# One place earlier for the scores in TensorE's order, and the canvas sum behind the second centring on VectorE (windowed attention on 9x9 images, eight Trainium2 cores)

## The chip, the cores and the metric

The kernel runs on the 8 cores of one Trainium2 chip. Each core takes 1,024 of the 8,192 images and works alone; no core waits for another. The metric is the device time of the slowest core in microseconds, and a timing is the median of several runs.

## What is computed

```python
x = x + conv_ref(group_norm(x))          # x: (8192, 9, 9, 64) float32

# group_norm: 32 groups of 2 channels over the 81 pixels of an image
# conv_ref:
qkv  = x @ w_qkv.T                        # per pixel, 4 heads of 16
win  = 16 windows of 3x3 pixels, stride 2 # overlapping
attn = softmax(q @ k.T / 4 + bias)        # 9x9 per window and head
out  = attn @ v
canvas[window pixels] += out              # overlapping windows are summed
h1 = layernorm(canvas @ w1.T + b1) * g + b   # 32 features
y  = gelu(h1) @ w2.T + b2
```

All tensors and all products are float32.

## The kernel before, in words

A core works through `NSTEP` = 64 steps of 16 images. Every engine runs one program of its own, in the order in which it is written, with semaphores between the engines. All engines have the same outer loop, `iteration(t)`, and each stage of a step s runs at its own lag: statistics and centring of step t, the Q/K/V products of step t-1 (`LAG_PROJ`), scores and softmax of step t-2 (`LAG_SCORE`), turning of the weights of step t-3 (`LAG_TURN`), attention times V (`attend`) of steps t-3 and t-4, the canvas of step t-5 (`LAG_PUT`), the hidden layer of step t-6 (`LAG_HID`), the output of step t-8. Most stages are done in two halves, j = 0 and j = 1, of 8 images each.

TensorE's iteration has four quarters r = 0 to 3. In each it turns a quarter of the weights (`turn_w`, L761) and ends with a quarter of `attend` (L775). Between them stand, in quarters 0 and 2, `scores` (L744), `turn_x` (L702), `project_v` (L726), and in quarter 0 also `hidden` (L798); in quarters 1 and 3 `project_qk` (L712), `output` (L823), and then `variance` (L805) or `spread_rstd` (L812). The attend at the end of quarter 3 is the first of its step, and reads `turned`, half 0.

VectorE's iteration is: `shift` half 0 (L599 adds the bias to the scores, L602 takes the maxima, L609 subtracts them), statistics and centring of half 0 (L569 to L591), `add_y` 0 (L653), `pixel_var` (L638), `invert` 0 (L616, L619), `shift` 1, statistics and centring of half 1, `add_y` 1, `invert` 1, `scale_hid` (L645), `sum_canvas` (L628, three additions).

ScalarE copies results out of PSUM (`copy_v` L433, `copy_k` L443, `copy_q` L422, `copy_w` L456, `copy_av` L463, `copy_hid` L473), computes the exponentials (L449), and every second iteration two GELUs (L487) with a table load before them and one behind. Its queue also issues the three loads of x (L480), between `copy_w` 3 and the exponential of half 1. GpSimd raises variances to -1/2 (L329, L369), normalises (L339), weighs (L355) and adds the bias of the output (`add_b2`, L387).

The DMAs that matter here are issued by the SP queue, in this order per iteration: `put_o` (L268), `get_v` (L249, 8 transfers), `get_o` (L275, loads the canvas), `place_w` half 0 (L259, 4 transfers, flat to turned), `put_v` (L233), `place_w` half 1, `store` (L225).

Waits that a moved step brings with it: `scores(s, j)` waits for the other half's `moved` (L599 is done with the PSUM bank that both halves share), and for `copy_q` and `copy_k` of its own half. `project_v(s, 0)` waits for `copy_k` of half 1 of the step before, since both use one PSUM bank. `project_qk(s, 0)` waits for `copy_v` of half 0. `hidden` waits for `canvas_summed`, `sum_canvas` for the landing of `get_o`, and `store` for `y_added` of both halves:

```python
for u in range(2):
    sp.wait_ge(y_added[u], s + 1)
```

Of the kernel before, what the change touches and what calls it, by code (L numbers as in the profile page):

```python
# [7 lines left out]
def build_windowed_attention(nc, x, wqk, wv, bias_tab, w1_rows, b1, ln_g, ln_b, w2_rows, b2, consts, out):  # L8
# [52 lines left out]
    with ctx:  # L61
# [143 lines left out]
        def runs(s):  # L205
            return 0 <= s < NSTEP

        def leaving(t):

            return [s for s in range(NSTEP) if t == s + LAG_OUT - (s >= NSTEP - 2)]  # L210
# [331 lines left out]
        def _(dve):  # L542
# [46 lines left out]
            def centre(s, j):  # L589
                after(dve, x_normed[j], s)  # L590
                nc.vector.tensor_tensor(view(xc[j], 0, P, 0, (PX, PAIRS), (1, PX)), view(ps, 0, P, XT, (PX, PAIRS), (1, PX)),  # L591
                                        view(gn_ag, 0, P, 8 * j, (2, PAIRS), (0, PX)), ALU.subtract).then_inc(x_centred[j], 1)
# [28 lines left out]
            def sum_canvas(s):  # L621


                dve.wait_ge(o_in[s % 2], landed(s))

                def add(to, start, *dims):
                    sums = view(canvas[s % 2], 0, P, to, *dims)
                    return nc.vector.tensor_tensor(sums, sums, view(canvas[s % 2], 0, P, start, *dims), ALU.add)  # L628

                add(1, 2 * KJ, (KI, 3), (GRID, 8 * GRID), (1, GRID - 1)).then_inc(columns_summed, 1)  # L630

                add(2 * KJ + GRID + GRID - 1, 2 * KI + 2 * KJ + GRID - 1, (WINS, 8), (GRID, GRID - 1))
                dve.wait_ge(columns_summed, s + 1)
                add(GRID, 2 * KI, (KJ, 2), (WINS, 8), (1, WINS - GRID)).then_inc(canvas_summed, 1)
# [21 lines left out]
            def iteration(t):  # L656
                if t == LAG_SCORE:
                    set_up()
                if runs(t - LAG_SCORE):
                    shift(t - LAG_SCORE, 0)  # L660
                if runs(t):
                    group_stats(t, 0)
                if runs(t):
                    group_var(t, 0)
                    centre(t, 0)
                for s in leaving(t)[:1]:
                    add_y(s, 0)
                if runs(t - LAG_HID):
                    pixel_var(t - LAG_HID)
                if runs(t - LAG_SCORE):  # L670
                    invert(t - LAG_SCORE, 0)
                    shift(t - LAG_SCORE, 1)
                if runs(t):
                    group_stats(t, 1)
                    group_var(t, 1)
                    centre(t, 1)
                for s in leaving(t)[:1]:
                    add_y(s, 1)
                if runs(t - LAG_SCORE):
                    invert(t - LAG_SCORE, 1)  # L680
                for s in leaving(t)[1:]:
                    add_y(s, 0)
                    add_y(s, 1)
                if runs(t - LAG_HID):
                    scale_hid(t - LAG_HID)
                if runs(t - LAG_PUT):
                    sum_canvas(t - LAG_PUT)

            whole(iteration)

        @block.tensor
        def _(pe):
# [143 lines left out]
            def iteration(t):  # L836
                for r in range(4):
                    j = r // 2
                    keep_awake(FILLING, t, YB)
                    if runs(t - LAG_TURN):  # L840
                        turn_w(t - LAG_TURN, r)
                    if r % 2 == 0:
                        if runs(t - LAG_SCORE):
                            scores(t - LAG_SCORE, j)
                        if runs(t):
                            turn_x(t, j)
                        if runs(t - LAG_PROJ):
                            project_v(t - LAG_PROJ, j)
                        if r == 0 and runs(t - LAG_HID):
                            keep_awake(BEFORE_HIDDEN, t - NSTEP, XT)  # L850
                            hidden(t - LAG_HID)
                    else:
                        if runs(t - LAG_PROJ):
                            project_qk(t - LAG_PROJ, j)
                        for s in leaving(t)[:1]:
                            output(s, j)
                        if r == 1 and runs(t - LAG_HID):
                            variance(t - LAG_HID)
                        for s in leaving(t)[1:] if r == 3 else []:
                            output(s, 0)  # L860
                            output(s, 1)
                        if r == 3 and runs(t - LAG_HID):
                            keep_awake(BEFORE_SPREAD, t - NSTEP, XT)
                            spread_rstd(t - LAG_HID)
                    late = t - LAG_TURN - (r < ATTEND)
                    if runs(late):
                        keep_awake(BEFORE_ATTEND, t - NSTEP, XT)
                        attend(late, (r - ATTEND) % 4)
# [75 lines left out]
```

## Time and profile before

| | |
|---|---|
| time before | 1159.04 us, median of 3 runs (1155.49 to 1159.21) |
| the profiled execution | 1154.39 us; spans of its cores 1140.5 to 1152.1 us |
| granted TensorE clock, by core | 0.987 to 0.995 of full speed |
| TensorE busy (slowest core) | 1042.8 us, 91% of the span |
| VectorE busy | 963.3 us, 84% |
| GpSimd busy | 886.2 us, 77% |
| ScalarE busy | 866.5 us, 75% |

The span is the time from a core's first instruction to its last in the profiled execution. Busy times are sums over the whole span; no engine is busy all the time, and issuing a DMA does not count as busy.

### The profile page before, as it was taken

The numbers are of one execution on the slowest core, as the hardware profiler recorded it, in microseconds if no ns is written. First come the engines' busy times: TensorE is split into PE (matmuls) and PEld (weight loads), VectorE is DVE, ScalarE is ACT, GpSimd is POOL, SyncE is SP. The second block draws the span as 40 slices with busy tenths as digits, with TensorE's granted clock in tenths as the row PEclk, the third lists the DMA queues.
The fourth block names the chain that finished last, engine by engine and source line by source line (L and its number), as shares of the span: only waits on it lengthen the run. The fifth ranks groups of instructions, "written<-read, shape, count | busy, mean of one in ns | idle before, by whom it ended". The sixth has DMA issues, their size and how long they took to land.

```text
span 1152.0 us, 54421 instructions; the slowest of 8 cores (1140.5 to 1152.1 us)
## 1 busy us (share of the span) xinstructions
PE 1042.8 (91%) x21790; PEld 876.6 (76%) x21790; DVE 963.3 (84%) x2891; ACT 866.5 (75%) x1726; POOL 886.2 (77%) x1163
## 2 busy tenths in 40 slices
PE   8988988999999999999898999899999999999977
PEld 7777877777877777777777777777778777777765
DVE  6988888888889888988888888888988988888732
ACT  4877787787788887778777778778778887877730
POOL 4768778778877877887877887887787787788632
PEclk9999999999999999999999999999999999999997
DMA  3577677778778777877777877777877777786662
GB/s 83 133 178 199 177 190 202 192 193 208 204 198 203 196 195 203 204 198 188 210 178 197 209 192 183 212 197 193 211 194 194 206 203 195 194 213 181 183 165 78
DMA packets 278509, 216.96 MB, mean 188 GB/s; under 512 B 107506, under 2 KB 242162, under 8 KB 278260
## 3 DMA queue, kind: packets, MB, share of 16 engines
q1 hardware_dynamic: 193012, 192.25, 63.1%
q10 hardware_dynamic: 85248, 21.24, 8.4%
q8 instruction: 174, 2.85, 1.1%
q14 instruction: 75, 0.61, 0.2%
HBM read 93.07 MB, written 82.58 MB: 152 GB/s over the span
## 4 chain that ended last, share of the span: by engine, by line
PE 41%; DVE 21%; issue 11%; SPq 10%; ACT 8%; DMA 4%; ACTq 3%; POOL 0%; DVEq 0%
PE ps L775 7%; PE ps L761 6%; PE ps L712 6%; PE ps L744 6%; DVE prob L609 5%; PE ps L823 5%; SPq L249 4%; ACTq L480 3%; PE ps L798 3%; DMA turned<-flat 3%; DVE canvas L628 3%; SPq L259 3%; PE ps L726 3%; PE ps L805 2%; DVE top L602 2%
## 5 line engine op out<-in xcount | busy, mean ns | idle before, releaser
L355 POOL TENSOR_TENSOR wgt<-prob,total 128x144 f32<-128x144 f32 x512 | 254.0, 527 | 4.4 <-DVE total L619 4.4
L443 ACT ACTIVATE kmask<-ps 32x360 f32<-32x360 f32 x512 | 236.2, 461 | 15.7 <-PE ps L712 11.2
L775 PE MATMUL ps<-turned,vd 128*32 128x72 f32 x8192 | 198.7, 236 | 38.1 <-DMA turned<-flat 36.0
L775 PEld LDWEIGHTS ps<-turned,vd 128*32 128x32 f32 x8192 | 161.6, 147 | 63.9 <-DMA turned<-flat 44.8
L609 DVE TENSOR_TENSOR prob<-score,top 128x288 f32<-128x288 f32 x256 | 186.0, 766 | 4.4
L712 PE MATMUL ps<-xn,wqk_s 128*128 128x360 f32 x512 | 178.4, 471 | 8.4 <-ACT vnat L433 8.0
L329 POOL TENSOR_TENSOR gn_rstd<-gn_var,minus_half 128x4 f32<-128x4 f32 x128 | 129.6, 1012 | 63.8 <-DVE gn_var L586 55.1
L449 ACT ACTIVATE prob<-prob 128x576 f32<-128x576 f32 x128 | 88.0, 687 | 113.5 <-issue 66.3
L365 POOL TENSOR_TENSOR hid_sq<-hid 128x324 f32<-128x324 f32 x64 | 54.4, 850 | 151.4 <-ACT hid L473 151.4
L761 PE MATMUL ps<-cst,wgt 128*128 128x128 f32 x1024 | 168.4, 287 | 0.5 <-ACT flat L456 0.5
L422 ACT ACTIVATE qbd<-ps,cst 128x480 f32<-128x480 f32 x256 | 159.2, 677 | 3.2
L369 POOL TENSOR_TENSOR ln_rstd<-ln_var,minus_half 108x12 f32<-108x12 f32 x64 | 145.3, 2270 | 11.9 <-DVE ln_var L638 11.8
L726 PE MATMUL ps<-wv_s,xn 128*90 128x128 f32 x1024 | 136.1, 276 | 6.8 <-ACT kmask L443 5.3
L744 PE MATMUL ps<-kmask,qbd 128*30 128x60 f32 x8192 | 141.8, 222 | 0.0
L339 POOL TENSOR_TENSOR xn<-xc,gn_rstd 128x180 f32<-128x180 f32 x256 | 127.0, 517 | 17.3 <-issue 0.4
L744 PEld LDWEIGHTS ps<-kmask,qbd 128*30 128x30 f32 x8192 | 121.3, 109 | 21.8 <-issue 21.6
L599 DVE TENSOR_TENSOR score<-ps,bias_s 128x480 f32<-128x480 f32 x128 | 83.2, 650 | 62.8 <-PE ps L744 62.7
L653 DVE TENSOR_TENSOR xres<-ps,xres 108x512 f32<-108x512 f32 (+1 forms) x128 | 70.5, 551 | 71.9 <-PE ps L823 71.9
L387 POOL TENSOR_TENSOR xres<-xin,b_row 108x768 f32<-108x768 f32 x64 | 129.8, 2027 | 0.0
L726 PEld LDWEIGHTS ps<-wv_s,xn 128*90 128x90 f32 x1024 | 117.1, 160 | 12.7 <-issue 11.9
L463 ACT ACTIVATE att<-ps 128x288 f32<-128x288 f32 x256 | 104.3, 407 | 29.0 <-PE ps L775 22.1
L761 PEld LDWEIGHTS ps<-cst,wgt 128*128 128x128 f32 x1024 | 108.0, 141 | 19.7 <-issue 0.8
(52 smaller groups left out, 1809.9 us busy)
## 6 DMA issues: line engine op xcount, KB each, us to landing
turned<-flat SPq DMA_DIRECT2D x512, 72.0 KB, 3.7
o_scr<-att SPq DMA_DIRECT2D x128, 288.0 KB, 4.7
canvas<-o_scr SPq DMA_DIRECT2D x64, 576.0 KB, 5.4
vd<-v_scr SPq DMA_DIRECT2D x512, 64.0 KB, 2.8
v_scr<-vnat SPq DMA_DIRECT2D x64, 360.0 KB, 3.9
xin<-in_x ACTq DMA_DIRECT2D x192, 108.0 KB
out_y<-xres SPq DMA_DIRECT2D x64, 324.0 KB
cst<-in_consts SPq DMA_DIRECT2D x1, 131.0 KB, 2.8
```

What stands on the lines that cost most here:

```text
L329: nc.gpsimd.tensor_tensor(gn_rstd[:, at], gn_var[:, at], minus_half[:, 0:4], ALU.pow).then_inc(gn_rstd_ready[j], 1)
L355: ins = nc.gpsimd.tensor_tensor(view(wgt[j], 0, P, w * PAIRS * P + hh * KEYS + 2 * w, (BLOCK, 16), (5, 3), (1, 3)), view(prob[j], 0, P, hh ...
L369: nc.gpsimd.tensor_tensor(ln_rstd[0:PART, :], ln_var[0:PART, :], minus_half[0:PART, 0:PARTS * 4], ALU.pow).then_inc(ln_rstd_ready, 1)
L387: nc.gpsimd.tensor_tensor(view(xres[s % RING], 0, XROWS, 0, (C, XPARTS), (XPARTS * C, 4), (1, C)), view(xin[s % XRING], 0, XROWS, 0, (4 * ...
L422: ins = nc.scalar.activation(view(qbd[j], 0, P, h * UNIT, (8 * UNIT, 8), (2 * UNIT, 4), (1, UNIT)), view(ps, 0, P, QB, (GP // 2, 8), (10, ...
L443: ins = nc.scalar.activation(kmask[j][n * 32:n * 32 + 32, n * QCOLS:(n + 1) * QCOLS], ps[n * 32:n * 32 + 32, KB:KB + QCOLS], ACT.Copy)
L609: ins = nc.vector.tensor_tensor(view(prob[j], 0, P, w * NT, (18, 32), (3, 3), (1, 3)), view(score[j], 0, P, 2 * w, (UNIT, 32), (5, 3), (1, ...
L712: ins = nc.tensor.matmul(ps[:, to:to + QCOLS], wqk_s[:, n * P:(n + 1) * P], xn[s % 2][:, j * QCOLS:(j + 1) * QCOLS], start=True, stop=True)
L726: ins = nc.tensor.matmul(view(ps, 0, GP, VK + kk * 4 * C + rr * 4, (VREST // 2, 2 * HD), (1, 4)), xn[s % 2][:, at:at + GP], wv_s[:, :], st ...
L744: ins = nc.tensor.matmul(view(ps, 32 * a, 2 * UNIT, to, (8 * UNIT, 2), (1, 2 * UNIT)), qbd[j][:, at:at + 2 * UNIT], view(kmask[j], 0, P, k ...
L761: ins = nc.tensor.transpose(ps[:, to:to + P], wgt[r // 2][:, at:at + P], order[w])
L775: ins = nc.tensor.matmul(view(ps, 64 * e + 32 * hp, 32, OB + a * 4 * NT, (16 * NT, 2), (1, 4 * NT)), view(vd[s % VRING], 0, P, at, (VREST, ...
```

## The change

TensorE's program takes `scores` out of quarters 0 and 2 and puts it into quarters 1 and 3, ahead of `project_qk`, with the halves swapped: quarter 1 now has the scores of half 1 (step t-2), quarter 3 those of half 0, and since these belonged to quarter 0 of the next iteration, they are of step t-1. VectorE's program has `sum_canvas` directly behind the centring of half 1, ahead of `add_y` 1, `invert` 1 and `scale_hid`. The other engines' programs are the same.

```diff
@@ VectorE, iteration
                     group_stats(t, 1)
                     group_var(t, 1)
                     centre(t, 1)
+                if runs(t - LAG_PUT):
+                    sum_canvas(t - LAG_PUT)
                 for s in leaving(t)[:1]:
                     add_y(s, 1)
                 if runs(t - LAG_SCORE):
@@
                 if runs(t - LAG_HID):
                     scale_hid(t - LAG_HID)
-                if runs(t - LAG_PUT):
-                    sum_canvas(t - LAG_PUT)
@@ TensorE, iteration
                     if r % 2 == 0:
-                        if runs(t - LAG_SCORE):
-                            scores(t - LAG_SCORE, j)
                         if runs(t):
                             turn_x(t, j)
@@
                     else:
+                        early = t - LAG_SCORE + j
+                        if runs(early):
+                            scores(early, 1 - j)
                         if runs(t - LAG_PROJ):
                             project_qk(t - LAG_PROJ, j)
```

TensorE, the middle of the run, from the start of quarter 1 to the end of quarter 2. Before:

```order
L761 MATMUL ps<-cst,wgt 128x128 x4
L712 MATMUL ps<-xn,wqk_s 128x360 x2
L823 MATMUL ps<-w_s,act_hid 108x256 x2
L805 MATMUL ps<-cst,hid_sq 108x4 x3
L775 MATMUL ps<-turned,vd 32x2x36 x16
L761 MATMUL ps<-cst,wgt 128x128 x4
L744 MATMUL ps<-kmask,qbd 30x2x30 x32
L702 MATMUL ps<-ident,xin 128x108 x3
L726 MATMUL ps<-wv_s,xn 90x32x4 x4
L775 MATMUL ps<-turned,vd 32x2x36 x16
```

The same quarters of TensorE now (the lines that are moved make no difference to the names, and line numbers here are given as in the kernel before):

```order
L761 MATMUL ps<-cst,wgt 128x128 x4
L744 MATMUL ps<-kmask,qbd 30x2x30 x32
L712 MATMUL ps<-xn,wqk_s 128x360 x2
L823 MATMUL ps<-w_s,act_hid 108x256 x2
L805 MATMUL ps<-cst,hid_sq 108x4 x3
L775 MATMUL ps<-turned,vd 32x2x36 x16
L761 MATMUL ps<-cst,wgt 128x128 x4
L702 MATMUL ps<-ident,xin 128x108 x3
L726 MATMUL ps<-wv_s,xn 90x32x4 x4
L775 MATMUL ps<-turned,vd 32x2x36 x16
```

The scores of half 1 (L744) moved up by five groups; the Q/K product, the output and the variance of quarter 1 have 32 score products more ahead of them, and the V product of quarter 2 has the same work ahead of it as before. Quarter 3 and the next quarter 0 change in the same way for half 0.

VectorE, from the variance of half 1 to the first scores of the next iteration. Before:

```order
L586 TENSOR_SCALAR gn_var<-gn_ag 128x4
L591 TENSOR_TENSOR xc<-ps,gn_ag 128x324
L653 TENSOR_TENSOR xres<-ps,xres 108x4x64
L616 TENSOR_REDUCE total<-prob 128x64
L619 RECIPROCAL total<-total 128x64
L645 TENSOR_TENSOR hid_sc<-hid,ps 128x324
L628 TENSOR_TENSOR canvas<-canvas 128x3x32x3
L628 TENSOR_TENSOR canvas<-canvas 128x8x3
L628 TENSOR_TENSOR canvas<-canvas 128x16x12
L599 TENSOR_TENSOR score<-ps,bias_s 128x480
```

The same stretch of VectorE now:

```order
L586 TENSOR_SCALAR gn_var<-gn_ag 128x4
L591 TENSOR_TENSOR xc<-ps,gn_ag 128x324
L628 TENSOR_TENSOR canvas<-canvas 128x3x32x3
L628 TENSOR_TENSOR canvas<-canvas 128x8x3
L628 TENSOR_TENSOR canvas<-canvas 128x16x12
L653 TENSOR_TENSOR xres<-ps,xres 108x4x64
L616 TENSOR_REDUCE total<-prob 128x64
L619 RECIPROCAL total<-total 128x64
L645 TENSOR_TENSOR hid_sc<-hid,ps 128x324
L599 TENSOR_TENSOR score<-ps,bias_s 128x480
```

The three additions of the canvas moved ahead of four instructions, among them the addition of the output (L653) for which the store waits.

## Rows read from the trace of the kernel before

**Rows 1.** The page, group of the score products: operation, count | busy us, mean ns | idle before.
```profile
L744 PE MATMUL ps<-kmask,qbd 128*30 128x60 f32 x8192 | 141.8, 222 | 0.0
```

**Rows 2.** Waits in 150:1050 us: engine line <- released by: us in total, times, longest.
```profile
PE ps L798 <- DVE canvas L628: 43.1, 51, 1.3
...
DVE score L599 <- PE ps L744: 47.8, 54, 1.2
```

**Rows 3.** ScalarE, timeline of 483 to 518 us: start, us, engine line operation.
```profile
483.44 0.61 ACT L433 ACTIVATE vnat<-ps 90x512 f32<-90x512 f32 x1 [1.24 <-PE ps L726]
...
504.77 1.86 ACT L443 ACTIVATE kmask<-ps 32x360 f32<-32x360 f32 x4
...
517.24 0.62 ACT L433 ACTIVATE vnat<-ps 90x512 f32<-90x512 f32 x1 [1.23 <-PE ps L726]
```

**Rows 4.** TensorE, timeline of the same cycle and the start of the next.
```profile
494.31 1.45 PE L712 MATMUL ps<-xn,wqk_s 128*128 128x360 f32 x4 [0.21 <-ACT vnat L433]
...
504.13 0.78 PE L775 MATMUL ps<-turned,vd 128*32 128x72 f32 x32 [0.20 <-DMA turned<-flat]
...
508.66 1.07 PE L798 MATMUL ps<-canvas,w_bd 128*64 128x128 f32 x20 [0.80 <-DVE canvas L628]
...
512.06 1.03 PE L823 MATMUL ps<-w_s,act_hid 128*108 128x256 f32 x4
...
522.18 0.78 PE L775 MATMUL ps<-turned,vd 128*32 128x72 f32 x32 [1.77 <-DMA turned<-flat]
...
524.83 1.04 PE L726 MATMUL ps<-wv_s,xn 128*90 128x128 f32 x8
525.80 1.07 PE L798 MATMUL ps<-canvas,w_bd 128*64 128x128 f32 x20
```

**Rows 5.** VectorE, timeline of the same stretch.
```profile
499.57 0.66 DVE L599 TENSOR_TENSOR score<-ps,bias_s 128x480 f32<-128x480 f32 x1 [0.90 <-PE ps L744]
...
501.05 1.92 DVE L609 TENSOR_TENSOR prob<-score,top 128x288 f32<-128x288 f32 x2
...
505.01 0.41 DVE L653 TENSOR_TENSOR xres<-ps,xres 108x256 f32<-108x256 f32 x1
...
506.93 1.67 DVE L628 TENSOR_TENSOR canvas<-canvas 128x288 f32<-128x288 f32 x3
...
509.99 0.83 DVE L609 TENSOR_TENSOR prob<-score,top 128x288 f32<-128x288 f32 x2
...
513.12 0.69 DVE L653 TENSOR_TENSOR xres<-ps,xres 108x512 f32<-108x512 f32 x1 [0.40 <-PE ps L823]
...
516.03 0.66 DVE L599 TENSOR_TENSOR score<-ps,bias_s 128x480 f32<-128x480 f32 x1 [0.89 <-PE ps L744]
```

**Rows 6.** GpSimd, timeline around the two places of the canvas sum.
```profile
504.77 1.02 POOL L329 TENSOR_TENSOR gn_rstd<-gn_var,minus_half 128x4 f32<-128x4 f32 x1
...
506.88 2.04 POOL L355 TENSOR_TENSOR wgt<-prob,total 128x144 f32<-128x144 f32 x4
```

**Rows 7.** The SP queue, timeline of its DMA issues.
```profile
505.50 0.32 SPq L225 DMA_DIRECT2D out_y<-xres  x1
...
514.89 0.37 SPq L275 DMA_DIRECT2D canvas<-o_scr  x1
515.35 2.43 SPq L259 DMA_DIRECT2D turned<-flat  x4
...
522.36 0.42 SPq L225 DMA_DIRECT2D out_y<-xres  x1
...
530.65 2.42 SPq L259 DMA_DIRECT2D turned<-flat  x4
```

**Rows 8.** The SP queue's store one iteration earlier.
```profile
488.60 0.32 SPq L225 DMA_DIRECT2D out_y<-xres  x1
```

**Rows 9.** DMAs of 150:1050 us: issues, KB each, median us to landing.
```profile
canvas<-o_scr SPq DMA_DIRECT2D x53, 576.0 KB, 5.3
turned<-flat SPq DMA_DIRECT2D x424, 72.0 KB, 3.6
```

## The prediction, made before the changed kernel was run

> **What bounds the kernel now.** I read the page first: by the table above no engine is full, so the period is set by a ring of waits that passes through several of them. The table of waits for 150 to 1050 us (53 iterations, so 900 / 53 = 16.98 us each) names two that touch the change: VectorE waits for the scores, 47.8 us in all or 0.90 us per iteration, and TensorE's `hidden` waits for the canvas sum, 43.1 us or 0.81 per iteration [rows 2].
>
> The timelines give the ring. ScalarE runs its GELU pair in every second iteration, so two iterations make a cycle. Follow one. `copy_v` of half 1 starts at 483.44 [rows 3]. ScalarE then issues the loads of x, takes an exponential, the K and Q copies, the GELU pair and `copy_v` 0, for which `project_qk` waits until 494.31 [rows 4]. TensorE goes on from there through output, variance, an attend and a turn to the scores of half 1, for which VectorE waits until 499.57 [rows 5]. VectorE runs without a pause from there to the end of the canvas sum, 506.93 + 1.67 = 508.60, and `hidden` starts at 508.66, after a wait [rows 4, 5]. TensorE reaches the V product of half 1, and the next `copy_v` 1, which waits for it, starts at 517.24 [rows 3]. The ring is 517.24 - 483.44 = **33.80 us for two iterations**, close to the mean 2 x 16.98 = 33.96. Both stages that the change moves stand in it.
>
> **The change, step by step.** *Scores earlier.* The scores of half 1 no longer stand behind output, variance and an attend. VectorE arrives 0.89 to 0.90 us before them now [rows 5]; they will be there long before it, so this wait goes: 0.9 us of every VectorE iteration. Nothing else on VectorE changes for it but the next wait, that for the output (0.40 us at 513.12 [rows 5]): the scores now stand ahead of that output, by 141.8 us / 128 groups = 1.1 us of work [rows 1]. This is paid only where VectorE is ahead of TensorE.
>
> *Canvas earlier.* The sum starts where `add_y` 1 starts now (505.01) in place of 506.93: 1.92 us earlier for `hidden` [rows 5]. With both edits the stretch from scores to `hidden` drops out of the old ring: without the wait and the 1.92, that ring is 33.80 - 0.9 - 1.9 = 31.0 us at most. It no longer decides.
>
> *What decides next: ScalarE.* From `copy_v` 1 at 483.44 ScalarE is the busy one through a GELU iteration and up to the K copy of half 1, which ends at 504.77 + 1.86 = 506.63: 23.19 us [rows 3]. `project_v` 0 has to wait for that copy. With the scores of half 0 gone from quarter 0, TensorE comes there a microsecond sooner and does wait. Then the V product 0.97 (524.83 to 525.80), and from `hidden` to the next `copy_v` 1 517.24 - 508.66 = 8.58 [rows 3, 4]; the work in that last stretch is the same, since the scores of half 1 only change places inside it. Sum 23.19 + 0.1 for two handovers + 0.97 + 8.58 = **32.84 us**, a full microsecond less than 33.80.
>
> *What also comes close: the SP queue.* This is the price of the canvas edit, and I cost it with every DMA that is behind it. The store waits for `add_y` 1, which now comes after the canvas sum, and everything for the next iteration is behind the store on SP: two stores of attention, eight loads of V, the canvas load and four transfers into `turned`, for which the attend of quarter 3 waits. The ring, over two iterations, has four parts. (a) TensorE, from that attend (504.13) to the end of the output (512.06 + 1.03 = 513.09), less its wait of 0.80 for the canvas: 8.16; it held one group of scores and holds one after the change, so the 1.1 us of rows 1 count neither way [rows 4]. (b) VectorE, from `add_y` 0 at 513.12 to the scores it could have taken at 516.03 - 0.89 = 515.14: 2.02; from `shift` 1 to the end of centring, 499.57 to 505.01: 5.44; then the canvas sum, now 506.93 to about 508.55: 1.6 [rows 5]; then `add_y` 1, 0.41. Sum 9.5 with the 0.03 of the handover. (c) The store 0.1 later. (d) From the store to the attend: two attends that waited show 504.13 - 488.60 = 15.53 and 522.18 - 505.50 = 16.68 [rows 4, 7, 8]. A short one is the store at 522.36, with the last of the four issues at about 530.65 + 1.85 = 532.5 and 3.6 to landing [rows 7, 9], 13.75. I take 15.3, nearer to the waited ones. The sum is 8.16 + 9.5 + 0.1 + 15.3 = **33.1 us**, with 31.5 and 34.5 for the two ends of (d).
>
> *Contention for the canvas sum.* The three additions take 1.67 us beside GpSimd's weighing (506.88 to 508.92). In the new place they meet the power of `group_rstd` 1, which runs from 504.77 to 505.79 and has 0.78 us left when the sum would start at 505.01 [rows 5, 6]. The same pair of subtractions takes 0.83 us at 509.99 and 1.92 at 501.05 [rows 5], so company can cost as much as the work. Bounds for the sum: nothing more than today, or the whole 0.78. I take 0.4, the middle, since the present 1.67 already holds some waiting. Ring (SP) becomes **33.5 us**. The Trainium skill (SBUF — State Buffer, section "Who interferes with whom") says that a VectorE instruction with two SBUF inputs contends with a GpSimd instruction that reads SBUF and that the one that starts first holds the port to its end. By that rule the sum pays the whole 0.78, and the SP ring would be 33.9.
>
> *Sum.* The new period is that of the longest ring, 33.5 us for two iterations, against 33.80 now. Between iterations 8 and 63, when all stages run, there are 28 such cycles: 28 x 0.3 = 8.4 us. The filling iterations gain or lose nothing that I can size. The profiled execution was 1154.39 us, so 1146; the median of the runs is 1159.04, 4.65 above it, and by that I forecast **1150 us**.
>
> **The rivals.**
> A. *SP does not bind.* If (d) is nearer to its short end, ScalarE's ring decides: 28 x (33.80 - 32.84) = 27 us less, **1132**. For it: the store is later while `place_w` 1 is not, so SP will stand idle ahead of it and may issue faster. Against it: both waited attends are long.
> B. *The gain is eaten.* Several rings then lie within 0.7 us of each other, and each has its own scatter (15.53 against 16.68 for the same stretch). Where the old ring led alone, the later of several now decides each time. That can cost the 0.3 us per cycle: **1158**, no change.
> C. *The canvas load becomes the bound: slower.* The canvas sum now stands ahead of `add_y` 1, whose store stands ahead of the next canvas load. This ring closes in one iteration: store 0.1, store to canvas load 514.89 - 505.50 = 9.39 [rows 7], landing 5.3 [rows 9], sum 2.0, `add_y` 0.4: 17.2 us, over the present 16.98. At 17.2 the time is 56 x 0.25 = 14 us more, **1173**. Against it: the next iteration has 530.65 - 522.36 - 0.46 = 7.83 for that stretch [rows 7]; with the mean of the two, 8.6, the ring is 16.4. The point from which it decides is a stretch of 9.2 from store to canvas load; today the ring does not exist, since the sum stands behind `add_y` 1.
> D. *No effect,* because the scores that come early have their own new waits (`moved`, `copy_q`). `moved` 0 comes about 0.7 us into the iteration's first `shift`, more than an attend and a turn ahead of the scores in quarter 1. I give it no time of its own; it is in B.
>
> **How the numbers follow.** Chances: a small gain by the SP ring 0.40, A 0.20, B with D 0.17, C 0.23. A measurement of this kernel can tell about 0.3%, 3.5 us, from no change. Faster by more than that: 0.40 + 0.20 = 0.60. Within it: 0.17. Slower: 0.23. The range from 1129 to 1170 takes in A and B and the part of C up to 11 us, and leaves out some 0.1 at either end together with what I have not seen; the forecast case alone would be 1142 to 1155, for a canvas sum of 0 to 0.78 us more and (d) within 0.3.
>
> **What would show it.** Right: the waits of L599 for the scores and of L798 for the canvas are nearly gone; TensorE waits at L726 for the K copy and at L775 for `turned` instead; VectorE waits at L653 for the output; the store comes some 2 us later after the end of centring; the first canvas addition lasts longer than now. Wrong: if L628 waits for its DMA in many iterations, C is at work; if L775 hardly waits and L726 does, A; if the waits of L744 for `moved` grow, D. The forecast fails if the stretch from store to attend changes its length by more than half a microsecond, since the SP ring has 0.3 us to give.

## The result, and the profile after

The changed kernel takes **1187.69 us** (median of 4 runs, 1182.64 to 1193.81) against 1157.26 for the kernel before on the same chip: ratio **1.0276, 95% interval 1.0249 to 1.0302**. It is slower by 2.8%, where the prediction had it faster by 0.6%. The profiled execution's spans are 1167.3 to 1185.5 us. A ratio, here and below, leaves out the few executions that were slow as a whole, mostly with a lower clock on one die; a median in us is over all executions.

The waits of the changed kernel between 150 and 1050 us (released by; us in total, times, longest), the counterpart of [rows 2]:

```profile
DVE xres L653 <- PE ps L823: 120.6, 53, 6.2
ACT prob L449 <- DVE prob L609: 72.4, 41, 2.6
...
PE ps L798 <- DVE hid_sc L645: 26.9, 36, 1.2
...
PE ps L775 <- DMA turned<-flat: 19.3, 19, 3.3
...
PE ps L744 <- issue: 15.9, 8, 2.7
...
PE ps L712 <- issue: 3.4, 2, 1.7
```

Both waits that the change was to remove are gone: VectorE's for the scores (47.8 us) and `hidden`'s for the canvas (43.1). Three have come or grown. VectorE waits 120.6 us for the output (L823), 2.3 per iteration, against 33.9 us before. `hidden` now waits for `scale_hid` (L645). And TensorE stops inside its own groups of score products, "issue", which is released by nothing that the profile shows.

One iteration of TensorE, from one `hidden` to the next, the counterpart of [rows 4]:

```profile
515.61 1.07 PE L798 MATMUL ps<-canvas,w_bd 128*64 128x128 f32 x20
516.61 0.79 PE L775 MATMUL ps<-turned,vd 128*32 128x72 f32 x32
517.33 0.66 PE L761 MATMUL ps<-cst,wgt 128*128 128x128 f32 x4
517.91 1.09 PE L744 MATMUL ps<-kmask,qbd 128*30 128x60 f32 x64
518.93 1.48 PE L712 MATMUL ps<-xn,wqk_s 128*128 128x360 f32 x4
520.24 1.03 PE L823 MATMUL ps<-w_s,act_hid 128*108 128x256 f32 x4
...
532.47 1.07 PE L798 MATMUL ps<-canvas,w_bd 128*64 128x128 f32 x20 [0.59 <-DVE hid_sc L645]
```

VectorE takes over where the output ends, the counterpart of [rows 5]:

```profile
521.31 0.69 DVE L653 TENSOR_TENSOR xres<-ps,xres 108x512 f32<-108x512 f32 x1 [1.73 <-PE ps L823]
...
524.66 2.87 DVE L609 TENSOR_TENSOR prob<-score,top 128x288 f32<-128x288 f32 x2
...
529.56 0.83 DVE L628 TENSOR_TENSOR canvas<-canvas 128x288 f32<-128x288 f32 x3
530.31 0.42 DVE L653 TENSOR_TENSOR xres<-ps,xres 108x256 f32<-108x256 f32 x1
530.64 0.74 DVE L616 TENSOR_REDUCE total<-prob 128x64 f32<-128x576 f32 x1
531.42 0.55 DVE L619 RECIPROCAL total<-total 128x64 f32<-128x64 f32 x1
531.89 0.43 DVE L645 TENSOR_TENSOR hid_sc<-hid,ps 128x324 f32<-128x324 f32 x1
```

This is a closed ring of one iteration, 532.47 - 515.61 = **16.86 us**: `hidden`, attend, turn, *scores of half 1*, Q/K product, output, then VectorE without a pause from `add_y` 0 to `scale_hid`, for which the next `hidden` waits. The kernel before had half of 33.80, 16.90. So the two edits, each of which removed a wait, left the period where it was. Between 150 and 1050 us, from one `hidden` to the next, the median iteration takes 16.87 to 16.94 us by core in the changed kernel and 16.90 to 16.92 in the kernel before; the mean takes 17.20 to 17.56 against 16.94 to 17.07. Most iterations are as long as before; the loss is in the others, and most of it comes from TensorE. One of them:

```profile
736.48 0.95 PE L744 MATMUL ps<-kmask,qbd 128*30 128x60 f32 x51
739.79 0.42 PE L744 MATMUL ps<-kmask,qbd 128*30 128x60 f32 x13 [2.36 <-issue]
740.13 1.98 PE L712 MATMUL ps<-xn,wqk_s 128*128 128x360 f32 x4
```

In the middle of 64 equal products TensorE stands for 2.36 us, and the Q/K product behind takes 1.98 us, not 1.48. The granted clock over these microseconds (column PEclk, behind the busy times):

```profile
736.00:745.00 9.00, 6.64 (x113) 4.72 (x114) 7.28 (x23) 4.30 (x9) 6.49 (x10) 0.81 0.58 156
```

0.81 is a mix of the two levels, 2.4 and 1.2 GHz: behind the standstill a part ran at 1.2. The `issue` waits of the matmuls (two more rows, L812 and L823, have 1.0 and 0.8) are 15.9 + 3.4 + 1.8 = 21 us of the 900 us, against 0.6 before. The slowest core's span is 1185.5 - 1152.1 = 33.4 us longer than before, so the pauses themselves are as long as some two thirds of the loss in this core. The drops in the clock add up to 10 us by my estimate: between 150 and 1050 us this core's clock record has seven stretches at 1.2 GHz, 24 us together or 12 us of work, and the kernel before has one. Five of the seven begin in or just behind pauses of 1.7 to 2.7 us, the other two behind waits of 2.5 and 3.3 us for `turned`. Where no clock drop followed (the pauses of 1.5 to 1.7 us at 536, 588, 711 and 1069 us), the iteration was 1.8 to 2.0 us longer than 16.86, so in this core a pause counts in full. The other cores agree: the one with the fewest pauses (10.4 us) has the shortest span (1167.3 us), the one with the most (21.4) the longest.

The SP queue's stretch from the store to the attend, part (d) of the prediction's second ring, in the same iteration:

```profile
513.94 0.32 SPq L225 DMA_DIRECT2D out_y<-xres  x1
...
529.33 0.80 PE L775 MATMUL ps<-turned,vd 128*32 128x72 f32 x32 [0.70 <-DMA turned<-flat]
```

529.33 - 513.94 = 15.39 us, where the prediction took 15.3.

### The profile page after: what moved, and what is told of

It is laid out like the page before. It is cut to its first block, busy times and chain, and to the rows that moved or that the text cites. A ratio compares the mean times of both kernels' runs of the same rounds, so it can differ in the third digit from the quotient of the medians.

```text
span 1185.5 us, 54421 instructions; the slowest of 8 cores (1167.3 to 1185.5 us)
## 1 busy us (share of the span) xinstructions
PE 1056.0 (89%) x21790; PEld 884.6 (75%) x21790; DVE 951.9 (80%) x2891; ACT 864.6 (73%) x1726; POOL 865.7 (73%) x1163
## 4 chain that ended last, share of the span: by engine, by line
PE 33%; DVE 29%; issue 12%; SPq 11%; ACT 8%; DMA 5%; ACTq 2%; POOL 0%; DVEq 0%
DVE prob L609 8%; PE ps L712 7%; SPq L249 6%; PE ps L775 5%; PE ps L744 5%; PE ps L761 4%; PE ps L798 4%; PE ps L823 4%; DMA turned<-flat 4%; DVE xres L653 3%; DVE total L616 3%; SPq L259 3%; ACT kmask L443 3%; DVE top L602 2%; PE ps L726 2%
## 5 line engine op out<-in xcount | busy, mean ns | idle before, releaser
L355 POOL TENSOR_TENSOR wgt<-prob,total 128x144 f32<-128x144 f32 x512 | 233.6, 489 | 51.0 <-DVE total L619 51.0
L609 DVE TENSOR_TENSOR prob<-score,top 128x288 f32<-128x288 f32 x256 | 231.9, 946 | 4.4
L653 DVE TENSOR_TENSOR xres<-ps,xres 108x512 f32<-108x512 f32 (+1 forms) x128 | 70.9, 554 | 160.0 <-PE ps L823 160.0
L712 PE MATMUL ps<-xn,wqk_s 128*128 128x360 f32 x512 | 194.8, 504 | 3.4 <-issue 3.4
L329 POOL TENSOR_TENSOR gn_rstd<-gn_var,minus_half 128x4 f32<-128x4 f32 x128 | 129.8, 1014 | 59.2 <-DVE gn_var L586 50.8
L744 PE MATMUL ps<-kmask,qbd 128*30 128x60 f32 x8192 | 142.1, 220 | 17.9 <-issue 17.9
L726 PE MATMUL ps<-wv_s,xn 128*90 128x128 f32 x1024 | 136.8, 277 | 19.8 <-ACT kmask L443 18.9
L744 PEld LDWEIGHTS ps<-kmask,qbd 128*30 128x30 f32 x8192 | 120.4, 108 | 40.8 <-issue 40.5
L726 PEld LDWEIGHTS ps<-wv_s,xn 128*90 128x90 f32 x1024 | 116.4, 159 | 28.3 <-issue 27.1
L387 POOL TENSOR_TENSOR xres<-xin,b_row 108x768 f32<-108x768 f32 x64 | 129.8, 2027 | 0.0
L712 PEld LDWEIGHTS ps<-xn,wqk_s 128*128 128x128 f32 x512 | 88.5, 192 | 45.0 <-issue 6.2
L365 POOL TENSOR_TENSOR hid_sq<-hid 128x324 f32<-128x324 f32 x64 | 50.8, 794 | 95.5 <-ACT hid L473 95.5
```

The lines of the kernel that those rows point to most:

```text
L329: nc.gpsimd.tensor_tensor(gn_rstd[:, at], gn_var[:, at], minus_half[:, 0:4], ALU.pow).then_inc(gn_rstd_ready[j], 1)
L355: ins = nc.gpsimd.tensor_tensor(view(wgt[j], 0, P, w * PAIRS * P + hh * KEYS + 2 * w, (BLOCK, 16), (5, 3), (1, 3)), view(prob[j], 0, P, hh ...
L387: nc.gpsimd.tensor_tensor(view(xres[s % RING], 0, XROWS, 0, (C, XPARTS), (XPARTS * C, 4), (1, C)), view(xin[s % XRING], 0, XROWS, 0, (4 * ...
L609: ins = nc.vector.tensor_tensor(view(prob[j], 0, P, w * NT, (18, 32), (3, 3), (1, 3)), view(score[j], 0, P, 2 * w, (UNIT, 32), (5, 3), (1, ...
L712: ins = nc.tensor.matmul(ps[:, to:to + QCOLS], wqk_s[:, n * P:(n + 1) * P], xn[s % 2][:, j * QCOLS:(j + 1) * QCOLS], start=True, stop=True)
L726: ins = nc.tensor.matmul(view(ps, 0, GP, VK + kk * 4 * C + rr * 4, (VREST // 2, 2 * HD), (1, 4)), xn[s % 2][:, at:at + GP], wv_s[:, :], st ...
```

## Experiments

All times are medians, each ratio is to the kernel before on the same chip, in brackets its 95% interval. I call a pause a gap of more than 0.2 us between two matmuls or weight loads of the same line, that begins between 60 and 1120 us, counted in the trace's instruction records. The last columns give the spread over the 8 cores of the profiled run.

| kernel | us | ratio | pauses, us per core | granted clock |
|---|---|---|---|---|
| before | 1157 | 1 | 0.6 to 3.9 | 0.987 to 0.995 |
| the change | 1187.7 | 1.0276 [1.0249, 1.0302] | 10.4 to 21.4 | 0.985 to 0.992 |
| e1 scores only | 1217.0 | 1.0504 [1.0479, 1.0529] | 0.8 to 4.8 | 0.967 to 0.978 |
| e2 canvas only | 1170.1 | 1.0087 [1.0050, 1.0124] | 1.5 to 4.5 | 0.974 to 0.988 |
| e3 half 0 early | 1163.7 | 1.0038 [1.0015, 1.0060] | 12.4 to 22.7 | 0.978 to 0.992 |
| e4 half 1 early | 1187.5 | 1.0256 [1.0231, 1.0282] | 5.4 to 9.0 | 0.978 to 0.986 |
| e5 scale_hid too | 1176.5 | 1.0163 [1.0087, 1.0239] | 3.4 to 7.5 | 0.969 to 0.991 |
| e6 old order, scale_hid | 1152.5 | 0.9958 [0.9926, 0.9990] | 0.9 to 5.3 | 0.975 to 0.992 |
| e7 output ahead | 1176.7 | 1.0192 [1.0167, 1.0216] | 2.6 to 9.0 | 0.989 to 0.994 |
| e8 weigh first | 1196.5 | 1.0342 [1.0298, 1.0387] | 10.6 to 15.9 | 0.986 to 0.993 |
| e9 output, variance ahead | 1247.0 | 1.0774 [1.0739, 1.0809] | 0 to 2.2 | 0.967 to 0.978 |
| e10 thin x loads | 1186.0 | 1.0242 [1.0194, 1.0291] | 11.1 to 26.1 | 0.980 to 0.992 |
| e11 late store | 1155.7 | 0.9993 [0.9967, 1.0020] | 1.9 to 9.5 | 0.979 to 0.994 |
| e12 all together | 1245.3 | 1.0779 [1.0727, 1.0832] | 0 to 2.2 | 0.965 to 0.984 |
| e13 half 1 behind variance | 1151.9 | 0.9961 [0.9938, 0.9983] | 1.4 to 5.3 | 0.980 to 0.991 |
| e14 the same, scale_hid | 1156.5 | 1.0000 [0.9978, 1.0022] | 2.0 to 8.3 | 0.960 to 0.977 |
| e15 the same, late store | 1160.2 | 1.0035 [1.0008, 1.0062] | 6.3 to 12.2 | 0.971 to 0.986 |

### The two edits apart, and the two halves

**e1** is the kernel before with the TensorE part of the diff alone, **e2** with the VectorE part alone. **e3** and **e4** are the changed kernel with one half of the scores back at its old place. The cuts here and below show the lines that are added; the call at the other place is gone each time.

```diff
  e3:                  if r % 2 == 0:
+                         if r == 2 and runs(t - LAG_SCORE):
+                             scores(t - LAG_SCORE, 1)
  e4:                  if r % 2 == 0:
+                         if r == 0 and runs(t - LAG_SCORE):
+                             scores(t - LAG_SCORE, 0)
```

> TensorE's edit alone; VectorE as before. Ring theory: in the changed kernel hidden waits for scale_hid of the step before, and one iteration is the ring hidden, attend, turn, scores, Q/K product, output, add_y 0, and VectorE's whole work up to what hidden waits for, 16.85 us. With the canvas sum back at the end it takes 1.6 us again in place of 0.75 and stands in that ring: 17.6 us per iteration or a little more, so about 1215 us with the fetch pauses of the changed kernel (1187 + 56 x 0.5 at least). Rival, the pauses: TensorE's order alone makes all of the loss, and the time is that of the changed kernel, 1180 to 1190.

> VectorE's edit alone; TensorE as before. Ring theory: the old ring from scores of half 1 to hidden loses only what the three additions save by standing elsewhere (1.6 to 0.75 us each iteration), the order itself gives nothing since hidden waits for scale_hid too: 56 x 0.85 = up to 48 us less than before if nothing else binds, 1115 to 1145. Few pauses inside TensorE's groups (before: 2 to 5 per core). Rival, the SP queue: the store is later behind the canvas sum and binds, 1155 or more.

> The changed kernel with the scores of half 1 back in quarter 2; half 0 stays early in quarter 3, canvas sum early. Ring theory: the output of quarter 1 has no scores ahead of it any more, so the time is that of the canvas edit alone, 1115 to 1145, and the wait of L653 for L823 falls from 2.3 us per iteration to under 0.8. Rival, the pauses: they come with the scores of half 0 just as well, and the time stays above 1165.

> The changed kernel with the scores of half 0 back in quarter 0; half 1 stays early in quarter 1, canvas sum early. Ring theory: the ring through scores 1, Q/K product and output stays whole, 16.85 us per iteration or more, and the time stays within 1175 to 1195. Rival, the pauses: half of the moved groups, so about half of the loss, 1170.

e1 took 1217 us, where 1215 was expected; that the number came so close is in part luck, as said below. VectorE's `add_y` 0 in two neighbouring iterations, and the canvas sum between them:

```profile
501.45 0.69 DVE L653 TENSOR_TENSOR xres<-ps,xres 108x512 f32<-108x512 f32 x1 [3.07 <-PE ps L823]
...
511.67 1.66 DVE L628 TENSOR_TENSOR canvas<-canvas 128x288 f32<-128x288 f32 x3
...
519.08 0.69 DVE L653 TENSOR_TENSOR xres<-ps,xres 108x512 f32<-108x512 f32 x1 [1.63 <-PE ps L823]
```

519.08 - 501.45 = 17.63 us, the ring of 16.86 with the canvas sum at 1.66 in place of 0.83. The rival forecast of 1180 to 1190 is out: TensorE's order alone costs 5.0%, more than the whole change. The early canvas sum gives 2.3% back, and the median iterations (17.60 to 17.62 us in e1) fit its being shorter in its new place. The expectation had counted the pauses of the changed kernel on top of the ring, and e1 hardly has them. What it has is a lower clock: in its slowest core the iterations between 60 and 1120 us are 19 us longer in all than 17.60 each, and 14 stretches at 1.2 GHz stand in those that are too long. And since e1 has the changed kernel's TensorE program instruction for instruction, with next to no pauses, that order alone does not make them.

e4 stays at the full loss (1187.5), e3 is nearly back (1163.7): the scores of half 1 ahead of the Q/K product and output carry the loss, as the ring says. The pauses do not follow the loss. e3 has as many as the changed kernel (12.4 to 22.7 us) and loses 0.4%; there the median iteration takes 16.5 to 17.0 us by core. e4 has fewer (5.4 to 9.0) and the same time as the change, since TensorE waits longer for `turned` in its slowest core, against 19.3 us in the change:

```profile
PE ps L775 <- DMA turned<-flat: 49.9, 41, 3.2
```

This fits that a stop of TensorE costs most where the ring has no slack, whatever the stop comes from.

But e2 and e3 were expected at 1115 to 1145, and this part of the expectation failed; e3's wait of L653 is 98.5 us too, 1.9 per iteration, where less than 0.8 was expected. In e2 TensorE waits for a DMA that before cost 14.1 us:

```profile
PE ps L775 <- DMA turned<-flat: 52.9, 32, 3.9
```

One such wait of 2.16 us, at 523.13, was followed by turns and scores that took 1.12 and 1.82 us in place of 0.66 and 1.09, at a granted clock of 0.51:

```profile
523.13 0.77 PE L775 MATMUL ps<-turned,vd 128*32 128x72 f32 x32 [2.16 <-DMA turned<-flat]
523.83 1.12 PE L761 MATMUL ps<-cst,wgt 128*128 128x128 f32 x4
524.87 1.82 PE L744 MATMUL ps<-kmask,qbd 128*30 128x60 f32 x64
```

So the SP queue's ring, which the prediction priced at 33.1 to 33.5 us, binds at times in e2 and can cost more than its own length, since stops like this one are followed by work at 1.2 GHz. e3 has it less (17.9 us) and has the pauses instead.

### What closes the ring

**e5** moves `scale_hid` up behind the canvas sum of the changed kernel. **e6** keeps TensorE's old order and puts VectorE's tail as `add_y` 1, `scale_hid`, canvas sum, `invert` 1. In the last steps, where two outputs leave at once, `scale_hid` stays at its old place in both.

```diff
  e5:                  sum_canvas(t - LAG_PUT)
+                  if runs(t - LAG_HID) and len(leaving(t)) < 2:
+                      scale_hid(t - LAG_HID)
                   for s in leaving(t)[:1]:
                       add_y(s, 1)
```

> The changed kernel with scale_hid moved up as well, directly behind the canvas sum. Ring theory: hidden waits for both, so only now does it start earlier; add_y 1 (0.34) and invert 1 (1.24) leave the ring of 16.86 us, 15.3 are left, and another ring binds at 16.6 to 16.9, the SP queue above all since its store is later still: 1155 to 1175. Rival, canvas sum alone was the right thing to move: no change against the changed kernel, 1182 to 1190.

> The kernel before with VectorE's tail in the order add_y 1, scale_hid, canvas sum, invert 1: what hidden needs comes 1.24 us earlier, and the store isn't delayed. Ring theory: the old ring of 33.8 us loses 1.24 once, the one-iteration ring as well: 1125 to 1145, with no growth of the waits for turned. Rival, the SP queue binds whatever the store does: 1155 to 1165.

e5 has 1176.5 us, just above its expectation, with a wide interval (its four times are 1168 to 1186): faster than the change, so `scale_hid` did hold the ring, but of the 1.58 us per iteration, 88 us in 56 iterations, only 11 us show. `turned` is waited for 47.5 us there, in the profile's slowest core. e6 is 0.4% faster than before where 1 to 3% was expected; its waits for `turned` are 43.6 us and its clock is down to 0.975.

**e7** moves the output of quarter 1 ahead of the scores, **e9** output and variance; in quarter 3 they stay where they are.

```diff
+                         for s in leaving(t)[:1] if r == 1 else []:
+                             output(s, 0)
  e9 only: +              if r == 1 and runs(t - LAG_HID):
  e9 only: +                  variance(t - LAG_HID)
                          early = t - LAG_SCORE + j
                          if runs(early):
                              scores(early, 1 - j)
```

> The changed kernel with the output of quarter 1 ahead of the scores and the Q/K product. Ring theory: scores (1.02) and Q/K product (1.31) leave the ring between hidden and add_y 0, VectorE no longer waits 1.7 us and more per iteration at L653, and the SP queue or the fetch pauses bind: 1155 to 1175. Rival, VectorE's collision in L609 (2.87 us) and the pauses are all of the loss: 1180 or more.

> The changed kernel with output and variance of quarter 1 both ahead of the scores and the Q/K product. Ring theory: when only the output stood ahead, VectorE's wait moved to L638, the next instruction, since the variance still stood behind scores and Q/K product; with both ahead 2.3 us leave the ring of 16.86 and it cannot bind: the wait of L638 and L653 together falls from 2.0 us per iteration to below 0.8, time 1145 to 1168. Rival: VectorE waits for something else in the same place and the time stays at 1177.

In e7 VectorE's wait moved by one instruction, from the output to the variance right behind:

```profile
DVE ln_var L638 <- PE ps L805: 106.8, 52, 3.1
```

The time fell by 11 us only, just above its expectation. e9 was to finish this and made the kernel 7.7% slower, far outside. The Q/K product now had scores, output *and* variance ahead of it, and ScalarE waits for it:

```profile
ACT kmask L443 <- PE ps L712: 128.5, 49, 3.8
...
PE ps L726 <- ACT kmask L443: 31.6, 63, 0.9
```

I read this as a second ring, which I hadn't laid out: Q/K product of one half, K copy, V product of the other half, attend, turn, scores, Q/K product of that half, its K copy, V product, `hidden`. Whatever stands ahead of a Q/K product is in it. In the changed kernel it is hidden under the first (13 waits of L726 for the K copy, 8.0 us in all); with 1.4 us more it leads. This ring is read from the waits and was not tested by itself, and e9 has one more wait that the change has not: VectorE's canvas sum waits 54.5 us for the canvas load, in every second iteration. Neither attempt to repair the seat of the scores by moving others past them got back to the time before.

### VectorE's collision, the pauses

In the changed kernel the first addition of the canvas starts beside GpSimd's power (L329), and the first subtraction of half 1 beside `widen_rstd` (L376). VectorE's single instructions first, then GpSimd's:

```profile
512.70 0.44 DVE L628 TENSOR_TENSOR canvas<-canvas 128x288 f32<-128x288 f32 x1
...
524.66 2.24 DVE L609 TENSOR_TENSOR prob<-score,top 128x288 f32<-128x288 f32 x1
...
512.46 1.02 POOL L329 TENSOR_TENSOR gn_rstd<-gn_var,minus_half 128x4 f32<-128x4 f32 x1
...
524.50 0.82 POOL L376 TENSOR_TENSOR ln_wide<-ln_rstd,nought 108x384 f32<-108x384 f32 x1
525.28 1.93 POOL L355 TENSOR_TENSOR wgt<-prob,total 128x144 f32<-128x144 f32 x4
```

**e8** lets GpSimd weigh half 0 ahead of `pixel_rstd` and `widen_rstd`.

> The changed kernel with GpSimd weighing half 0 ahead of pixel_rstd and widen_rstd. Collision theory: the pair of subtractions of half 1 waits for widen_rstd and two weighings now (2.87 us in place of 1.9); beside the weighings alone it takes 1.9 or less, 1.0 us leave the ring of 16.86: 1155 to 1170. Rival: the subtraction is as long beside any GpSimd work, no change, 1182 to 1190, or slower since the variance of the pixels comes later.

The time rose to 1196.5 where 1155 to 1170 was expected; the rival had allowed for it, but most of the reason is another. The subtractions and the canvas additions in the changed kernel (count | busy us, mean ns):

```profile
L609 DVE TENSOR_TENSOR prob<-score,top 128x288 f32<-128x288 f32 x204 | 187.5, 959 | 3.5
L628 DVE TENSOR_TENSOR canvas<-canvas 128x288 f32<-128x288 f32 x156 | 43.4, 331 | 0.0
```

and in e8:

```profile
L628 DVE TENSOR_TENSOR canvas<-canvas 128x288 f32<-128x288 f32 x153 | 145.9, 1007 | 11.5 <-DMA canvas<-o_scr 11.3
L609 DVE TENSOR_TENSOR prob<-score,top 128x288 f32<-128x288 f32 x204 | 112.8, 592 | 3.5
```

The collision of L609 is gone, 187.5 to 112.8 us, 1.5 us per iteration, as the collision theory says. But GpSimd's later instructions now lie beside the canvas sum, which went from 43.4 to 145.9 us, 2.0 us per iteration: 3.16 us for the three additions at 518.08, of which the last takes 2.05, beside `add_b2` (L387). Both stand in the ring. So these collisions are as large as the edits themselves, and where they fall is decided by the order of GpSimd. The later scaling adds waits of TensorE's weight loads:

```profile
PEld ps L812 <- POOL ln_wide L376: 33.9, 47, 1.0
```

**e10** cuts the loads of x to 4 of their 108 rows from the fifth step on, so its results are those of stale rows. In the changed kernel these loads are 17.2 of 173.5 MB.

```diff
+                rows = XROWS if s < XRING else 4
```

> The changed kernel, its loads of x cut to 4 of 108 rows after the first four steps (the output then is that of stale rows); the number of DMAs, the waits and all instructions stay. Fetch theory, contention: the pauses inside TensorE's groups (10 to 21 us per core) come from instruction fetches that queue behind data; with about a seventh of the traffic gone they fall by a third or more, time 1172 to 1180. Rival, pace: TensorE runs through a long stretch without a wait and outruns its fetches whatever the traffic; pauses and time unchanged, 1183 to 1190.

The pauses stayed (11.1 to 26.1 us per core) and so did the time, 1186. Less traffic from these loads doesn't shorten them. In the DMA records of the changed kernel's slowest core, each of the 14 pauses ends 1.3 to 1.6 us after a 16 KB transfer of the instruction queue q8 has landed; 10 of these transfers had begun only 0.1 to 1.0 us before TensorE stopped. In all eight cores there are 101 pauses, and all end 1.2 to 1.7 us after such a landing. In the kernel before (cores 0 and 4) the few short pauses in midstream end 1.3 to 1.6 us after such a landing too, but the transfer began 1.7 to 2.2 us before the stop. I read this as TensorE waiting for its code, but I have not changed the code loading itself, and why the transfer starts late stays open. That TensorE outruns its loading where it waits little for others is not shown either: e1, e9 and e12 wait much and pause little, but e8 and e10 wait 39.7 and 45.9 us at `hidden`, more than the changed kernel's 26.9, and pause as much as it does.

### The same scores early, but in nobody's way

**e13** is the kernel before with one edit: the scores of half 1 stand behind the variance of quarter 1, ahead of its attend, 1.3 us earlier than before. **e14** adds e6's tail of VectorE, **e15** and **e11** (e6 with it) the late store:

```diff
  e13:                 if r == 1 and runs(t - LAG_HID):
                           variance(t - LAG_HID)
+                      if r == 1 and runs(t - LAG_SCORE):
+                          scores(t - LAG_SCORE, 1)
  e11, e15 (SP):       place_w(t - LAG_TURN, 0)
+                  for s in leaving(t - 1):
+                      store(s)
```

**e12** is e9 with `scale_hid` up and the late store.

> The kernel before with one edit: the scores of half 1 stand behind the variance of quarter 1 (ahead of the attend), so nothing VectorE waits for comes later. Ring theory: the loss of the changed kernel is the seat ahead of the Q/K product and the output, not the early scores; here VectorE's wait of 0.9 us for the scores goes and no new wait at L653 comes: 20 to 40 us less than before if the SP queue allows it, 1125 to 1145, at worst no change (1155). Rival, early scores cost by themselves (collision in L609, pauses on TensorE): 1165 or more.

> The same seat for the scores of half 1, and VectorE's tail add_y 1, scale_hid, canvas sum, invert 1. Ring theory: both rings through VectorE are over 2 us shorter than before, the SP queue and ScalarE's 32.8 us bind: 1120 to 1145. Rival: gains of this kind are eaten by pauses and clock drops as in the other shortened kernels: 1148 to 1160.

> The same with the late store on SP. If the waits for turned were what held the kernel without it, 1115 to 1135; if the pauses do, no different from it, within 5 us.

> The kernel with the old TensorE order and VectorE's tail add_y 1, scale_hid, canvas sum, invert 1, and on SP the store moved behind place_w 0 of the next iteration. SP theory: the store's wait for add_y 1 no longer holds back the loads and place_w 0 behind it; the waits for turned (43.6 us in 900) fall below 15, clock drops become rare, 1120 to 1140. Rival: place_w 0 is late for the length of the queue itself, no change, 1148 to 1156.

> The changed kernel with output and variance ahead in quarter 1, scale_hid behind the canvas sum, and the late store. All three rings are shorter; what is left is ScalarE's ring of 32.8 us for two iterations, 16.4 each, and the pauses: 1120 to 1145. Rival: the pauses grow as TensorE waits less, 1150 or more.

e13 is faster than before by 0.4% [0.2%, 0.6%], a small difference but clear of the noise, and 36 us faster than the change: scores that come 1.3 us earlier cost nothing by themselves, the seat ahead of the Q/K product and the output does. What an earlier place still costs VectorE is not settled by it, since its subtractions (L609) meet GpSimd elsewhere: 162.2 us in e13, 157.1 before, 187.5 in the change. VectorE's wait for them has left the list of its longest waits, as in the change:

```profile
DVE xres L653 <- PE ps L823: 59.3, 70, 2.4
...
PE ps L775 <- DMA turned<-flat: 28.5, 29, 3.6
PE ps L798 <- DVE canvas L628: 25.7, 36, 1.3
```

The gain is under 5 us, where 20 to 40 was expected. Waits for `turned` have doubled from 14.1. e14 (1120 to 1145 expected) and e15 don't get further, although what `hidden` waits for on VectorE is done earlier there: 55.0 and 29.8 us of waits for `turned`, clocks down to 0.960 and 0.971, and in e15 pauses of 6 to 12 us. The late store of e11 did cut the waits for `turned`, from 43.6 us to

```profile
PE ps L780 <- DMA turned<-flat: 7.9, 9, 1.9
```

(L780 is the attend there), and yet e11 took 1155.7 us, no less than e6 (the two intervals overlap): 34.3 us of waits for `copy_v` at the Q/K product and more pauses took their place. e12, expected at 1120 to 1145, has e9's fault and its time. No version tried beats the kernel before by more than 0.4%; e13 and e6 are level.

The metric is the slowest of eight cores, and it hides a part of this. The median core takes 1149 us in the kernel before, 1142 in e6 and e13 and 1140 in e14, so the shorter rings do give 0.6 to 0.8% there. The slowest core is 5 to 6 us behind the median one in the kernel before and 14 us behind in e14, where stalls fall on single cores.

## Why the prediction was wrong, point by point

The forecast was 1150 us, in a range of 1129 to 1170; measured were 1187.7. Its period of 33.5 us for two iterations is close to the 2 x 16.86 = 33.72 of an undisturbed pair, but by luck: the ring that it stands for is another one. That difference makes 6 us of the 38. Most of the rest is in single iterations, for which the sum has no term.

1. **The old ring, 33.80 us, with both moved stages in it:** right as far as the trace goes; e6 and e13, which shorten it, are the only kernels faster by more than the noise.
2. **"With both edits the stretch ... drops out of the old ring ... the 1.92":** this step failed. I took `hidden` to wait for the canvas sum alone. It waits for `scale_hid` of the step before as well (the semaphore `ln_scaled`, `after(pe, ln_scaled, s)` in `hidden`), which the list of waits ahead of the prediction leaves out and which is now the last of the two. Moving the canvas ahead of the others moved them behind it, and `hidden` starts no earlier by the order; what the additions save (0.83 us) is lost again in point 6. The trace before had no row for this wait, since the canvas sum stood last. e5 gives 11 us back by moving `scale_hid`.
3. **The output behind the scores, "paid only where VectorE is ahead":** mis-sized. I priced 1.1 us and put it into no ring. VectorE is ahead in every iteration once its other wait is gone: L653 went from 0.64 us per iteration to 2.3. With point 2 it closes the ring of 16.86 us that I did not list. e4 against e3, 1187.5 to 1163.7, is the price of the seat ahead of the Q/K product and the output.
4. **ScalarE's ring of 32.84:** never reached; no kernel of this study ran at 16.4 us per iteration in the mean. Whether the ring is right stays open.
5. **The SP ring, 33.1 to 33.5:** real, but not the binding one in the change (19.3 us of waits for `turned`). Its part (d) was taken as 15.3 us and shows 15.39, so this term did not fail there, although the prediction named it as the one that would. In e2 the waits for `turned` are 52.9 us, and the clock falls behind some of them.
6. **Contention for the canvas sum, 0.4 us more:** wrong in sign. The first addition starts with 0.8 us left of GpSimd's power and takes 0.44, all three 0.83 instead of 1.67. By the rule quoted from the Trainium skill (SBUF — State Buffer, "Who interferes with whom") it would have waited for the power's end; it did not, and the measurement decides. For the subtraction of half 1 rule and trace go the same way, and the trace further: it starts when `widen_rstd` has 0.66 us left and takes 2.24 us where it takes 0.46 beside an idle GpSimd; e8's order takes 1.5 us per iteration out of L609 and puts 2.0 into the canvas sum. I had not priced this collision, 2.87 us for the pair against 1.92 in [rows 5], and it eats the 0.83 us that the canvas sum gains.
7. **Rival C, slower:** the sign was in the forecast at 0.23, but by another mechanism. The canvas load is no bound: no wait of L628 for a DMA is among the waits listed for the changed kernel. Its price was also worked out a little high: 17.2 - 16.98 is 0.22 us per iteration, not 0.25.
8. **Rival B, scatter eats the gain:** the nearest of all in kind, though 30 us short in size. The period stayed at 16.9, and what came on top was a term that the sum puts at nothing: TensorE's pauses, 21 us in the slowest core, and up to 10 us by the clock. In the kernel before the pauses are 0.6 to 3.9 us per core, and none of the rows read announced more.

## What to carry to other kernels

Before an instruction is moved to free a waiting engine, list every semaphore of that waiter, not only the one the profile names: the one that came second takes over at once. A wait removed from one engine is worth only what the new longest ring leaves, so lay out the rings that pass through the *new* seat, here the output and the K copies behind the scores. A ring without slack passes stalls on: in the slowest core of the changed kernel a pause of 1.5 to 1.7 us made its iteration 1.8 to 2.0 us longer. So give stalls a term of their own in the sum. Put a step that must come earlier at the latest seat that still frees its waiter (e13), not at the first that is possible.

## What the runs showed of the hardware

- TensorE can stop for up to 2.7 us in the middle of 64 equal products and their 64 weight loads (1.09 us of work) with nothing to wait for that the profile shows: 10 to 21 us per core in the changed kernel, 0.6 to 4 in the kernel before. Every one of the changed kernel's 101 stops ends 1.2 to 1.7 us after a 16 KB transfer of the instruction queue. Thinner data traffic did not change it (e10).
- Stops of 1.7 to 3.3 us, by a pause or by a DMA, were followed seven times in the changed kernel's slowest core by a stretch at the 1.2 GHz level, while others of 1.5 to 2.3 us were not. e1, with a mean wait of 1.75 us ahead of each `hidden`, had a mean clock of 0.97.
- VectorE's three canvas additions take 0.83 us beside a GpSimd power of four columns, 1.67 beside its weighings and 3.16 beside `widen_rstd` and `add_b2`.
